# Graph stage of an eight-core kernel: neighbour rows taken from a product of the sorted points through DRAM, scores in 32 by 32 parts

### What is the reference?

```python
for inds in inds_list:                      # four sorted orders
    neigh = gather(feats, inds)             # window of 10 points in sorted order
    gf = jnp.concatenate([jnp.broadcast_to(center, (B, N, k, C)), neigh - center], axis=-1)
...
x16 = x.astype(jnp.float16).astype(jnp.float32)
qh = x16.reshape(B * N, k, nheads, headdim)
scores = jnp.einsum('bihd,bjhd->bhij', qh, qh) / np.float32(np.sqrt(headdim))
attn = jax.nn.softmax(scores, axis=-1)
out = jnp.einsum('bhij,bjhd->bihd', attn, qh).reshape(B * N, k, total)
fused = out @ W_lin.T + b_lin
...
h1 = jnp.einsum('oc,bnkc->bonk', W_conv1, g1)
h1 = _lrelu(_instance_norm(h1, (2, 3)))
feats1 = h1.max(axis=-1)
# the same once more with W_lin2, W_conv2 on feats1: 64 channels out
```

### What was edited?

Each order's sorted points (`ext`) are multiplied once a pass with the weights (`spread_rows`: six tiles of 87 rows, f32), copied by ScalarE with each row four times side by side, written to DRAM in six DMAs (`write_rows`) so that a row lies at shifted places, and read back by the chunk copies as the stationary rows of the product. The first two blocks, whose windows are clamped, get their rows from a small product of their own (`clamped`, `first_rows`). The scores no longer use block-diagonal areas: each block takes four products of 32 by 32, one for a head, straight from `dif`. The centre's weights now have the neighbour's subtracted (`wl`, on GpSimd in the preparation), and `centre_rest` on VectorE puts the f16 remainder of the centres into rows that were free. `ys` per step, its copies and `first_area` go. The ring areas are given back at the product (`h_ready`) instead of at the scores' step (`y_ready`).

```diff
@@ -66,6 +66,15 @@
 PART = CHUNK // 2
 PARTS = CHUNK // PART
 
+SHIFTS = PB + K - 1
+REACH = (SHIFTS - 1) // PB
+RUN = (N + K) // PB // 2
+ROWS = 2 * RUN + REACH + 1
+LAST_BLOCK = N // PB
+HEAD_ROWS = (REACH + 1) * (PB * ROWS - 1)
+
...
@@ -591,8 +609,11 @@
         put("act", g + 2, "ext_copy", p)
         put("dve", g + 2, "leaky", p, 0)
         put("dve", g + 3, "leaky", p, 1)
-        put("act_first", g + 3, "first_area", p * CHUNKS)
         put("act", g + 3, "ctr16_copy", p)
+        put("dve", g + 4, "centre_rest", p)
+        for n in range(4):
+            put("pe", g + 4 + n // 2 * 3, "spread_rows", p, n)
...
@@ -750,19 +778,38 @@
 
         def chunk(q, part):
 
-            first = q % CHUNKS * CHUNK
-            lo, hi = part * PART, min(pieces(q), (part + 1) * PART)
+            p = q // CHUNKS
+            l = p // B
+            O = OUTC[l]
+            first = q % CHUNKS * CHUNK * GB
+            lo, hi = part * PART * GB, min(pieces(q), (part + 1) * PART) * GB
+            if part == 0:
+                if q % CHUNKS == 0:
+                    sp.wait_ge(S["rows_written"], 16 * (6 * p + 3))
+                elif q % CHUNKS == 1:
+                    sp.wait_ge(S["rows_written"], 16 * (6 * p + 6))
+                if q >= AREAS:
+
+                    sp.wait_ge(S["h_ready"], chunk_end(q - AREAS))
             if q % CHUNKS == part == 0:
-                sp.wait_ge(S["edges_done"], q // CHUNKS + 1)
-            sp.wait_ge(S["dif_ready"], pieces_of(q, hi - 1, False))
-            sp.wait_ge(S["dve_dif_ready"], pieces_of(q, hi - 1, True))
-            if q >= AREAS and part == 0:
-
-                sp.wait_ge(S["y_ready"], units(chunk_end(q - AREAS)))
-            for h in range(GH // 2 if part == 0 and q in SHARED_CHUNKS else GH):
-                rows = slice(32 * h, 32 * h + 32)
-                sp.dma_start(area[q % AREAS][rows, lo * GB // BG:hi * GB // BG, h, :, :].rearrange("p g c t -> p g (c t)"),
-                             dif[q // CHUNKS % B][rows, (first + lo) * GB // BG:(first + hi) * GB // BG, :, :].rearrange("p g c t -> p g (c t)")).then_inc(chunk_ready[q % AREAS][part], 16)
+                lo = 2
+            hi = min(hi, LAST_BLOCK + 1 - first)
+            src = windows[p]
+            for h in range(GH):
+                sp.dma_start(ys[l][q % AREAS][32 * h:32 * h + PB * K, lo:hi, :].rearrange("p j o -> p (j o)"),
+                             bass.AP(src.tensor, src.offset + (h * HEAD_ROWS + first + lo + REACH) * O,
+                                     [[ROWS * O, PB], [ROWS * O, K], [1, (hi - lo) * O]])).then_inc(chunk_ready[q % AREAS][part], 16)
+
+        def write_rows(p, half):
+
+            O = OUTC[p // B]
+            dst = windows[p]
+            groups = XW_GROUPS[p // B]
+            sp.wait_ge(S["rows_copied"], group_number(p, len(groups) * (half + 1) // 2))
+            for r in range(PB):
+                sp.dma_start(bass.AP(dst.tensor, dst.offset + (r * ROWS + half * RUN + REACH) * O,
+                                     [[O, RUN], [(PB * ROWS - 1) * O, GH * (REACH + 1)], [1, O]]),
+                             tile_rows(p // B, half * PB + r).rearrange("m (u o) -> m u o", o=O)).then_inc(S["rows_written"], 16)
 
         keys = [(KEYS_SLOT, w, k) for w in (0, 1) for k in range(NC)]
...
+            if q % CHUNKS == 1:
+                write_rows(q // CHUNKS, 1)
             if q == 3:
...
@@ -823,18 +878,19 @@
             b = p % B
             d4 = blocks_of(b)[:, 0]
             pool.wait_ge(S["first_half_ready"], p + 1)
+            pool.wait_ge(S["rows_product"], group_number(p, 0))
             if p >= B:
 
-                pool.wait_ge(S["y_ready"], units((p - B + 1) * STEPS))
-            pool.tensor_tensor(d4[:, 0:2], window(ext[b], 5, [[0, 2], [0, PB], [1, K]]),
-                               ctr[b][:, 0:2 * PB].rearrange("p (j i) -> p j i", i=PB).unsqueeze(3).to_broadcast([P, 2, PB, K]),
-                               ALU.subtract).then_inc(S["edges_written"], 1)
-            pool.wait_ge(S["edges_written"], p + 1)
+                pool.wait_ge(S["scores_ready"], (p - B + 1) * STEPS)
+            c4 = clamped[:, :, 0:PB * K].rearrange("p t (i k) -> p t i k", i=PB)
+            pool.tensor_copy(c4, window(ext[b], 5, [[0, 2], [0, PB], [1, K]])).then_inc(S["edges_written"], 1)
+            pool.wait_ge(S["edges_written"], 5 * p + 1)
             for i in range(4):
                 w = K - 6 - i
-                last = pool.tensor_tensor(d4[:, i // PB, i % PB, 6 + i:K], ext[b][:, 10 + i:11 + i].to_broadcast([P, w]),
-                                          ctr[b][:, i:i + 1].to_broadcast([P, w]), ALU.subtract)
-            last.then_inc(S["edges_done"], 1)
+                pool.tensor_copy(c4[:, i // PB, i % PB, 6 + i:K], ext[b][:, 10 + i:11 + i].to_broadcast([P, w])).then_inc(S["edges_written"], 1)
+            pool.wait_ge(S["edges_written"], 5 * (p + 1))
+            pool.tensor_tensor(d4[:, 0:2], c4, ctr[b][:, 0:2 * PB].rearrange("p (j i) -> p j i", i=PB).unsqueeze(3).to_broadcast([P, 2, PB, K]),
+                               ALU.subtract).then_inc(S["edges_done"], 1)
...
-        def first_area(q):
...
-        def y_copy(x):
...
+        def rows_copy(p, n):
...
+            tiles = XW_GROUPS[l][n]
+            bank = ps_y[n % 2]
+            act.wait_ge(S["rows_product"], group_number(p, n) + 1)
+            if n == 0 and p:
+
+                act.wait_ge(S["rows_written"], 16 * 6 * p)
+            if l and n == len(XW_GROUPS[l]) // 2:
+                act.wait_ge(S["rows_written"], 16 * (6 * p + 3))
+            for k, a in enumerate(tiles):
+                last = act.activation(tile_rows(l, a).rearrange("m (h t o) -> m h t o", h=GH, o=O),
+                                      bank[0:RUN, k * GH * O:(k + 1) * GH * O].rearrange("m (h o) -> m h o", o=O).unsqueeze(2).to_broadcast(
+                                          [RUN, GH, REACH + 1, O]), ACT.Copy)
+            if n < len(XW_GROUPS[l]) - 1:
+                last.then_inc(S["rows_copied"], 1)
+            else:
+                if p >= B:
+
...
+        def spread_rows(p, n):
+
+            l = p // B
+            O = OUTC[l]
+            groups = XW_GROUPS[l]
+            bank = ps_y[n % 2]
+            number = group_number(p, n)
+            if p == n == 0:
+                pe.wait_ge(S["rows_ready"], B * METHODS)
+            if n == 0:
+                pe.wait_ge(S["ext_ready"], p + 1)
+            if number >= 2:
+                pe.wait_ge(S["rows_copied"], number - 1)
+            for k, a in enumerate(groups[n]):
+                last = pe.matmul(bank[0:RUN, k * GH * O:(k + 1) * GH * O], window(ext[p % B], a % PB + a // PB * PB * RUN, [[PB, RUN]]),
+                                 keep["ww"][l][:, :], start=True, stop=True, skip_group_check=True)
+            if n == len(groups) - 1:
+                pe.wait_ge(S["edges_done"], p + 1)
+                at = len(groups[n]) * GH * O
+                for t in range(2):
+                    for h in range(GH):
+                        last = pe.matmul(bank[32 * h:32 * h + 32, at + t * O:at + (t + 1) * O], clamped[:, t, :], keep["ww"][l][:, h * O:(h + 1) * O],
+                                         start=True, stop=True, skip_group_check=True)
+            last.then_inc(S["rows_product"], 1)
+
         def scores(x):
             l, p, g, cgs, jg, jp = layer(x)
-            O = OUTC[l]
             q = chunk_of(x)
             gi = g % CHUNK
-            dbd = area[q % AREAS]
-            blocks = [(g * GB + u, gi * GB + u) for u in range(GB)]
-            pe.wait_ge(chunk_ready[q % AREAS][gi // PART], 16 * GH * (q // AREAS + 1))
+            if g == 0:
+                pe.wait_ge(S["edges_done"], p + 1)
+            pe.wait_ge(S["dif_ready"], pieces_of(q, gi, False))
+            pe.wait_ge(S["dve_dif_ready"], pieces_of(q, gi, True))
             if x >= 2:
                 pe.wait_ge(S["scores_folded"], x - 1)
             bank = ps_s[x % 2]
             pe.matmul(bank[:, :], keep["ind"][:, :], keep["off"][:, :], start=True, stop=False, skip_group_check=True)
-            for u, (j, d) in enumerate(blocks):
-                last = pe.matmul(bank[:, u * 32:u * 32 + 32], dbd[:, d // BG, :, :, d % BG].rearrange("p h c -> p (h c)"), dif[p % B][:, j // BG, :, j % BG],
-                                 start=False, stop=u == GB - 1, skip_group_check=True)
+            for u in range(GB):
+                j = g * GB + u
+                for h in range(GH):
+                    d = dif[p % B][32 * h:32 * h + 32, j // BG, :, j % BG]
+                    last = pe.matmul(bank[32 * h:32 * h + 32, u * 32:u * 32 + 32], d, d, start=False, stop=u == GB - 1, skip_group_check=True)
             last.then_inc(S["scores_ready"], 1)
-            k = GB // (1 + l)
-            for u, (j, d) in enumerate(blocks):
-                n = units(x) + u // k
-                if u % k == 0 and n >= 2:
-                    pe.wait_ge(S["y_copied"], n - 1)
```

(106 more changed lines are left out.)

76 lines of the change are left out of this document (41 added, 35 removed).

### What does the profiler show before the change?

How to read it: one execution, slowest core, us unless ns; L and a number is a source line. 1 busy time by engine, 2 the same in 40 slices (tenths; PEclk the granted TensorE clock), 3 DMA queues, 4 the chain that set the end, 5 groups by cost and what they waited for, 6 DMA issues and landing times.

```text
span 351.7 us, 12509 instructions; the slowest of 8 cores (341.5 to 351.7 us)
## 1 busy us (share of the span) xinstructions
PE 277.6 (79%) x4998; PEld 204.0 (58%) x5043; DVE 218.9 (62%) x720; ACT 148.8 (42%) x479; POOL 148.5 (42%) x300
## 2 busy tenths in 40 slices
PE   1448618586897978997998875889999998879993
PEld 1427217366775777886598874256666765444431
DVE  5997997975865998878677995514323342453001
ACT  4945948162553547675567564012111111121111
POOL 4737478559983669954398652220000000000000
PEclk9999878699598999999699998899999999998887
DMA  3378122403656034621477879477999999999300
GB/s 35 34 203 255 68 44 49 76 4 78 138 113 150 4 71 96 132 59 23 81 207 202 231 200 307 136 250 205 317 249 309 306 266 312 327 294 354 118 0 15
DMA packets 95616, 55.55 MB, mean 158 GB/s; under 512 B 57731, under 2 KB 76399, under 8 KB 95558
## 3 DMA queue, kind: packets, MB, share of 16 engines
q1 hardware_dynamic: 91942, 54.20, 56.7%
q10 hardware_dynamic: 3616, 0.55, 0.9%
HBM read 48.70 MB, written 0.26 MB: 139 GB/s over the span
## 4 chain that ended last, share of the span: by engine, by line
PE 46%; DVE 15%; POOL 14%; issue 7%; ACT 6%; DMA 2%; SPq 1%; ACTq 1%; POOLq 0%; DVEq 0%
PE ps_qk L1652 8%; PE ps_acc L1712 4%; PE ps_v L1672 4%; POOL dif L744 4%; DVE ring L1255 3%; PE ps_acc L1950 3%; POOL pn L870 3%; ACT unused L925 2%; POOL ring_vo L744 2%; POOL e L857 2%; DVE ring L1241 2%; PE ps_v L1212 2%; DVE pt L1385 2%; PE ps_qk L1180 1%; DMA ring<-dif 1%
## 5 line engine op out<-in xcount | busy, mean ns | idle before, releaser
L870 POOL TENSOR_TENSOR pn<-e,oz 128x480 f32<-128x480 f32 x44 | 45.2, 1027 | 3.4
L993 ACT ACTIVATE e<-e 128x160 f32<-128x160 f32 x44 | 14.8, 336 | 48.3 <-POOL e L857 48.3
L1385 DVE STREAM_TRANSPOSE pt<-pn 128x512 f32<-128x512 f32 x44 | 30.9, 701 | 6.0 <-POOL pn L870 6.0
L857 POOL TENSOR_TENSOR e<-fs,mx 128x160 f32<-128x160 f32 x44 | 20.3, 461 | 30.4 <-DVE mx L1370 30.3
L1908 POOL MEMSET e_mhalf<- 64x1 f32 x1 | 0.1, 98 | 74.7 <-DVE x L1851 74.7
L1190 PE MATMUL ps_pt<-wc,ring 128*128 128x32 f16 (+1 forms) x352 | 23.9, 187 | 2.6 <-ACT ys L988 2.6
L1190 PE MATMUL ps_o<-wc,ring 128*128 128x32 f16 (+1 forms) x352 | 24.0, 186 | 0.8 <-issue 0.7
L1191 PE MATMUL ps_pt<-wc,ring 128*128 128x32 f16 (+1 forms) x352 | 24.0, 187 | 0.3 <-issue 0.3
L1191 PE MATMUL ps_o<-wc,ring 128*128 128x32 f16 (+1 forms) x352 | 23.9, 186 | 0.0
L1190 PEld LDWEIGHTS ps_pt<-wc,ring 128*128 128x128 f16 x352 | 20.7, 99 | 3.0 <-ACT ys L988 3.0
L1190 PEld LDWEIGHTS ps_o<-wc,ring 128*128 128x128 f16 x352 | 20.7, 98 | 0.8 <-issue 0.8
(11 more groups left out here) (414 smaller groups left out, 801.0 us busy)
## 6 DMA issues: line engine op xcount, KB each, us to landing
ring<-L_attn_wkv SPq DMA_DIRECT2D x40, 256.0 KB, 5.5
ring<-L_ffn_ew SPq DMA_DIRECT2D x36, 256.0 KB, 10.9
ring<-L_attn_wq SPq DMA_DIRECT2D x20, 256.0 KB, 5.2
ring<-L_attn_wo SPq DMA_DIRECT2D x20, 256.0 KB, 5.6
ring_qk<-L_attn_wq SPq DMA_DIRECT2D x12, 256.0 KB, 4.7
ring_qk<-L_attn_wkv SPq DMA_DIRECT2D x12, 256.0 KB, 3.7
ring_vo<-L_attn_wkv SPq DMA_DIRECT2D x12, 256.0 KB, 4.5
ring_vo<-L_attn_wo SPq DMA_DIRECT2D x12, 256.0 KB, 5.4
```

Source lines behind the costliest of these rows:

```text
L857: pool.tensor_tensor(e[:, x % 3, :, :], fs[:, x % 2, :, :], mx[:, x % 2, :].unsqueeze(2).to_broadcast([P, GB, K]), ALU.subtract).then_inc( ...
L870: pool.tensor_tensor(pn[:, x % 2, :, 0:PB * K].rearrange("p u (i k) -> p u i k", i=PB), e[:, x % 3, :, :].unsqueeze(2).to_broadcast([P, GB ...
L993: act.activation(e[:, x % 3, :, :], e[:, x % 3, :, :], ACT.Exp, scale=SC).then_inc(S["exp_ready"], 1)
L1385: dve.transpose(pt[:, x % 2, :], pn[:, x % 2, :, :].rearrange("p u c -> p (u c)")).then_inc(S["pt_ready"], 1)
```

### How fast was the old version?

| what | value |
|---|---|
| time, median of two runs | 362.61 us (362.11 to 363.11) |
| profiled execution, its own time | 353.46 us |
| its span, slowest core (all cores 341.5 to 351.7) | 351.7 us |
| busy: PE, PEld, DVE, ACT, POOL | 277.6, 204.0, 218.9, 148.8, 148.5 us |
| first and last fold of scores (graph steps) | 53.0 and 208.1 us |
| mean granted TensorE clock, slowest core | 0.916 |
| DMA moved | 55.55 MB, 95616 packets, of them 57731 under 512 B |
| 180 to 200 us | DMA share 0.76, 187 GB/s |
| 200 to 350 us | PE busy 131.04 us, DMA share 0.77, 236 GB/s |

### What was predicted before the run?

The graph stage was taken as bound in turn by TensorE, GpSimd and the chain ending in the block-diagonal copy. Savings of 6 + 3 + 3 + 5 + 1 - 5 = 13 us, rounded to 12, gave 350.5 us, range 341 to 362.

### Did it help?

Slower: a run takes 66.6% more time than it did.

The changed kernel takes 600.6 us (median of 11 runs, 586.42 to 608.5), the kernel before 364.52 us (10 runs, 352.83 to 368.12). In some executions of either kernel the cores of one die run at a lower clock and the time is a few per cent longer; without these the ratio is 1.666 (95% interval 1.658 to 1.674): two thirds slower, where 350.5 us were forecast. The profiled execution spans 585.3 us against 351.7.

The account below looks back on a forecast made before the run.

Parts of the forecast that it names:

- The way through DRAM: Later layer of the graph stage: the rows' way through DRAM costs an estimated 3 us of waits, beside larger weight loads.
- The strongest way to the other side: Layer-two passes: written rows come back late and hold weight loads on SyncE's queue, costing 15 to 20 us; about 368 us.
- Weight product out, small score products in: TensorE steps: 0.97 us product goes, 64 small score products add 0.4 us; net 6 us over roughly 16 TensorE-bound steps.
- The six products of the points: TensorE, each pass: six f32 products of 128 or 256 columns take 1.4 to 2.8 us, about 0.2 us a step.
- Scores wait for no copy: Turns of passes: copy waits go, 3.1 us at 126 us, about as much at the next layer-two turn, about 5 at 202.
- the four steps of slack: Turn at 202 us: the read-back is due only four steps later, so about 5 us of copy and issues go.
- Attention and experts only start earlier or later: Stages behind the graph stage: they keep their work and should only start earlier.

### Why was the prediction wrong?

**Main cause.** The DMAs that write the rows to DRAM and read them back run on 3 of the 16 DMA engines, and the cause is the shape of one side: 87 rows written, 3 by 10 rows read. With the writes laid out as 96 rows and the reads as 30 rows, and nothing else changed (the reads then fetch other data of the same size), the kernel took 407.66 us instead of 600.6, and by the profiled spans 178 of the 234 us lost came back. The writes alone brought 107 us (479.91 us) and the reads alone 117 (476.7 us). With the true rows read as three DMAs of 10 rows, and writes of 96, it took 433.98 us. Writes of 128-byte packets ran at 250 packets in a microsecond with 87 rows and at 1023 with 96. While only a read-back of 3 by 10 rows ran, three packets were open at once in 98% of the time. The Trainium skill, DMA: Bandwidth & Descriptors, section "Why a DMA increments its semaphore by 16 and not by 1", states how the number is found: the largest one up to 16 that divides the slowest dimension of both sides. That gives 3 engines for 87 rows and 16 for 96, and 3, 15 and 10 for the three kinds of read. The trace agrees: the number of 4-byte packets rose by 13 for each of 24 writes and by 12 for each of 96 reads when 87 rows became 96 and 3 by 10 became 30, which is one for each engine that was added.

Step by step:

- **The way through DRAM was put at 3 us of waits.** This is the step that failed. It cost 230 us: TensorE stood 120.3 + 109.8 us for rows. In one pass of the second layer alone 32.5 us went by from the rows' being ready to the landing of their three writes of 348 KB, about 12 us behind earlier read-backs and about 20 us for the writes. The prediction gives no rate for these DMAs and does not ask how many engines one of them gets, although the block copies before had 32 rows a DMA and these had 87 and 3.
- **The strongest way to the other side was late rows in the layer-two passes, with weight loads held behind them, at about 368 us.** The mechanism was named rightly, though it acts in all four passes, and its size was wrong by a factor of more than ten (15 to 20 us against 230). It was priced as a short wait in a pass, and not as a rate at which every byte of the rows has to pass.
- **Weight product out, small score products in: net 0.35 to 0.5 us a step on 16 steps, 6 us.** Where no stop falls in, the 64 small products took 0.65 us and the 16 large ones before 0.56, so they were even cheaper than the 0.95 us forecast. (The 0.97 us that the forecast took out of a step as the weight product include about 0.2 us of centre products, which stayed.) But their instructions cost what their arithmetic does not. With writes of 96 rows and reads of 30, weight loads stood 54.7 us ahead of the small products with nothing that released them: 18.4 us once 48 of the 64 were left out (397.59 us), 35.2 us once each read was cut to 4 blocks (374.91 us). Before the change the corresponding row had 2.5 us in the same stage. The stops are waits for TensorE's own instructions: of 20 that lasted over 0.9 us, 47.3 us together, 19 lie whole multiples of 256 TensorE records apart, and each ends 1.3 to 1.6 us after a 16,384-byte instruction packet landed. So this step turned from a gain into a loss of its own, hidden by the larger one.
- **TensorE's speed was taken as unchanged.** The sum has no term for it. The 32 f32 matmuls of a layer-two product, with their weight loads, mostly took 1.65 us in the kernels with the new scores, at a granted clock of 0.50, where most before took 0.90 at 1.00; at 1.00 the new ones took 0.91 too. The six products of the points, put at 1.4 to 2.8 us a pass, took about 2.8 us in the first layer and 5.6 in the second, at 0.50 as well. What lowered the clock is open.
- **Scores wait for no copy: 11 us at the turns.** The wait did go: before, TensorE's scores stood 9.4 + 2.5 us for block copies, after not at all. Its place was taken by the product, which needs the rows; the four steps of slack of a few microseconds each could not cover 32.5 us.
- **Attention and experts only start earlier or later.** Right: 124.7 us from attention's first instruction to the end before, 119.8 after.

With writes of 96 rows and reads of 30, 55.6 us by the spans were left over. Cutting the reads to 4 blocks brought 28 to 34 us of them, 25 us of it in stops for instructions. The other 21.5 us lie in the stops that remained (22.3 us, against some 8 us of the same kind before) and at the lower clock; how they share it is read from the traces only, and no run shows it.

### What carries over to other kernels?

Before moving data by a new DMA, write down the first dimension of both sides and ask on how many engines it can run: 96 rows did what 87 could not, and one dimension of 30 what 3 by 10 could not. The sign in a profile is a chain full of DMA beside a DMA share of 2 or 3 tenths and a flat rate. And when a few large products are replaced by many small ones, count the instructions as well as the columns: here 64 small products in 0.65 us needed 128 instructions, which did not always arrive in time.

### What did the hardware show that was not expected?

- TensorE can stand still in the middle of a run of products with no semaphore (2.47 us after the 40th of 64; up to 5.8 us), more so with more instructions and with busier DMA engines. Ahead of the small products its weight loads stood 54.7 us with the writes and reads spread, 35.2 us with each read cut to 4 blocks as well, and 18.4 us with three quarters of the small products left out in its place. The profile's page lists a queue of kind instruction with 46 packets and 0.75 MB, 16 KB each; the stops come whole multiples of 256 TensorE records apart and end 1.3 to 1.6 us after such a packet lands. The Trainium skill, Runtime: NRT & Kernel Launch, section "Instruction fetch mechanics", says that the stream is refilled in blocks of 16 KiB, 256 instructions, by the sequencer's own DMA queue, and the trace agrees. It also says that crossing a block is mostly hidden; in the kernel with writes and reads spread it was not, with 47.3 us in 20 such stops.
- The granted clock can be at its lower level, 0.50, with TensorE busy 30.95 of 37 us (small score products, reads cut to 4 blocks), where 30.97 us of the products before the change had 0.91. Busy time alone did not decide it.
- A DMA on 3 engines leaves the others free: a weight load beside the read-back raised the rate from 82 to 348 GB/s in one slice, and SyncE's issue of a write lasted up to 23.0 us (from 233.6 us on) while the share of the DMA engines was 0.22.
